# Second 8-expert layer: half A's routing inside attention, and the down product of the 32-expert section one step later

## The diff under test

Attention's batches are no longer a loop: all 16 are written out. In batches 5, 9 and 13 the variance of the quarter that is done is computed. In eight batches (6 to 13) ScalarE normalises two tiles of half A twice, to fp32 and to fp16 rows; GpSimd subtracts to get the low rows; one batch on, TensorE turns both parts through PSUM bank 6, ScalarE copies them to fp16, TensorE multiplies with the router weights in the same bank, and ScalarE copies the logits out. VectorE ranks half A in steps 5 to 7 of batch 14, places it in steps 2 to 5 of batch 15, and computes its expert numbers in step 7. GpSimd issues eight of its scatters between the last batch's masks and the other eight behind them. Chunks 4 and 5 of half B are normalised, turned and scored inside attention's finish; chunks 6 and 7, the placing of half B and its scatters stay behind attention. The placing also copies one PSUM result to SBUF. In `f1` the down product of unit u-2 is done in step u, where that of u-1 was, and the copy, turn and addition of its sum one step later too. Some semaphores and loads are merged.

```diff
         def at_steps(eng, project, step, finish):
             project(0, 0)
-            step(0, 0, True, False, False)
-            step(1, 1, True, True, False)
-            for b in range(2, 6):
-                step(b, b % 2, True, True, True)
-            with eng.Fori(3, BATCH // 2 - 1) as j:
-                step(j * 2, 0, True, True, True)
-                step(j * 2 + 1, 1, True, True, True)
-            step(BATCH - 2, 0, True, True, True)
-            step(BATCH - 1, 1, False, True, True)
+            for b in range(BATCH):
+                step(b, b % 2, b + 1 < BATCH, b > 0, b > 1)
             finish(BATCH - 1, 1)
+
+        PREPARE_FROM, WINDOW_FROM, PIECES = 6, 7, BATCH // 2
+        WINDOW_AT, PREPARE_AT = 3, 5
+        def window(b, h):
+            return b - WINDOW_FROM if h == WINDOW_AT and 0 <= b - WINDOW_FROM < PIECES else None
+        def prepared(b, h):
+            return b - PREPARE_FROM if h == PREPARE_AT and 0 <= b - PREPARE_FROM < PIECES else None
...
+            def early_turn(b, i):
+                pe.wait_ge(S("at_qk"), (b + 1) * 4 + 1)
+                pe.wait_ge(S("ea_lo"), i + 1)
+                for k in range(BATCH_T):
+                    row = rows[:, 2 * i + k, :]
+                    pe.matmul(PS[:, 6, k * P:(k + 1) * P], row[:, 0:P], ident16[:, :], start=True, stop=True)
+                    ins = pe.matmul(PS[:, 6, SEQ + k * P:SEQ + (k + 1) * P], row[:, P:2 * P], ident16[:, :], start=True, stop=True)
+                ins.then_inc(S("ea_xT"), 1)
+            def early_logits(i):
+                pe.wait_ge(S("ea_x"), i + 1)
+                for k in range(BATCH_T):
+                    ps, tk = PS[:, 6, k * E0:(k + 1) * E0], slice(k * P, (k + 1) * P)
+                    pe.matmul(ps, piece_x(i, 0)[:, tk], hi["wr"][:, :], start=True, stop=False)
+                    pe.matmul(ps, piece_x(i, 1)[:, tk], hi["wr"][:, :], start=False, stop=False)
+                    ins = pe.matmul(ps, piece_x(i, 0)[:, tk], lo["wr"][:, :], start=False, stop=True)
+                ins.then_inc(S("ea_logits"), 1)
...
                     if mixing:
                         scores_t(b - 1, h)
+                    i = window(b, h - 1)
+                    if i is not None:
+                        early_logits(i)
                     scores(b, p, h)
+                    i = window(b, h)
+                    if i is not None:
+                        early_turn(b, i)
+                    if b == BATCH - 1 and h == 1:
+                        pe.wait_ge(S("at_v"), BATCH)
+                        f0_route_pe(pe, 2, 6, SEQ)
...
                     if more and h in PROJECT_AT:
+                        i = window(b, h - 1)
+                        if i is not None:
+                            pe.wait_ge(S("ea_lg"), i + 1)
                         project(b + 1, PROJECT_AT[h])
...
+            def prepare(i):
+                act.wait_ge(S("ea_nmr"), i // (PIECES // 2) + 1)
+                if i > 1:
+                    act.wait_ge(S("ea_lo"), i - 1)
+                for k in (2 * i, 2 * i + 1):
+                    act.activation(xn[:, 1, k % 4, :], X[:, k, :], ACT.Identity, bias=nmr[:, k:k + 1], scale=rstd[:, k:k + 1])
+                for k in (2 * i, 2 * i + 1):
+                    ins = act.activation(rows[:, k, 0:P], X[:, k, :], ACT.Identity, bias=nmr[:, k:k + 1], scale=rstd[:, k:k + 1])
+                ins.then_inc(S("ea_xn"), 1)
+            def early_x(i):
+                act.wait_ge(S("ea_xT"), i + 1)
+                act.activation(XH[:, i % 2 * 2 * SEQ:(i % 2 + 1) * 2 * SEQ], PS[:, 6, :], ACT.Copy).then_inc(S("ea_x"), 1)
+            def early_lg(i):
+                act.wait_ge(S("ea_logits"), i + 1)
+                act.activation(lg_raw[:, 2 * i:2 * i + 2, :], PS[:, 6, 0:BATCH_T * E0].rearrange("p (k e) -> p k e", e=E0),
+                               ACT.Copy).then_inc(S("ea_lg"), 1)
...
+                elif b == BATCH - 1:
+                    if h == 0:
+                        g.wait_ge(S("f0_pos"), 3)
+                        g.wait_ge(S("ea_lo"), PIECES)
+                    f0_scatter(g, 1, h)
+                    if h in (4, 6):
+                        p1_low_rows(g, 1, HALF_C + (h - 4) // 2)
...
+            else:
+                for k in range(HALF_T // 2, HALF_T):
+                    f0_scatter(g, n, k)
+                ln_pool(g, s, PARTS - 1)
+                p1_low_rows(g, n, CHUNKS - 2)
+                p1_low_rows(g, n, CHUNKS - 1)
...
-                if 1 <= u <= UNITS:
-                    down(u - 1)
+                if 2 <= u <= UNITS + 1:
+                    down(u - 2)
                 if 0 <= u + 2 < UNITS:
                     ups(u + 2)
-                if u > U1 and u % U1 == 2:
+                if u > U1 and u % U1 == 3:
                     by_token(u // U1 - 1)
```

## The program it belongs to

```python
x = x + 0.5 * ffn8(layernorm(x))     # 8 experts, the best one per token, 128 -> 512 -> 128, exact gelu
x = x + attention(layernorm(x))      # 16 heads of 8, causal softmax
x = x + 0.5 * ffn8(layernorm(x))     # the same weights again
x = x + 0.5 * ffn32(layernorm(x))    # 32 experts of 128 -> 64 -> 128, 6 of 40 per token
x = x + linear_attention(layernorm(x))
x = x + 0.5 * ffn32(layernorm(x))

def ffn8(x, wr, br, w1, b1, w2, b2):
    scores = einsum('bsh,he->bse', x, wr) + br
    expert_id = argmax(scores, axis=-1)
    h = gelu(einsum('bsh,ehf->ebsf', x, w1) + b1[:, None, None, :], approximate=False)
    y = einsum('ebsf,efh->ebsh', h, w2) + b2[:, None, None, :]
    return einsum('ebsh,bse->bsh', y, one_hot(expert_id, 8))
```

## Where the time went without the edit

| | |
|---|---|
| median of 3 runs | 1374.27 us (1374.03 to 1376.91) |
| the profiled execution | 1374.73 us, span 1373.0 us |
| TensorE matmul busy | 1155.6 us (84%) |
| VectorE busy | 1037.5 us (76%) |
| ScalarE busy | 700.3 us (51%) |
| GpSimd busy | 678.3 us (49%) |
| last step of attention's residual | 554.09 us |
| first product of the second 8-expert layer's experts on the chain of waits | 609.05 us |
| first product of the section `f1` on it | 746.05 us |

### Profiler output for the unedited kernel

One profiled execution on the slowest core, in us unless ns is written; L12 is line 12 of the kernel. 1 busy time (PEld: TensorE's weight loads), 2 busy tenths in 40 slices (PEclk: granted clock), 3 DMA queues, 4 the chain that ended last, 5 costly groups with the idle time before them and its releaser, 6 DMA issues.

```text
span 1373.0 us, 28055 instructions
## 1 busy us (share of the span) xinstructions
PE 1155.6 (84%) x9480; PEld 684.1 (50%) x9480; DVE 1037.5 (76%) x2493; ACT 700.3 (51%) x1208; POOL 678.3 (49%) x821
## 2 busy tenths in 40 slices
PE   1179976988999997339996889999999999999998
PEld 1167753565666564237773335444454444545443
DVE  6755665788888884655555888888988988888885
ACT  2234441545555554224333556757666576666664
POOL 5750421753333334370142975656655566565664
PEclk9999995889999997559997999999999999999999
DMA  8331220100000000033112533333333333334453
GB/s 246 127 100 48 81 69 1 27 6 1 2 0 0 0 1 1 10 91 109 40 49 63 138 98 104 117 103 109 117 116 110 107 111 120 107 111 114 128 137 103
DMA packets 90739, 107.15 MB, mean 78 GB/s; under 512 B 13806, under 2 KB 54512, under 8 KB 89980
## 3 DMA queue, kind: packets, MB, share of 16 engines
q1 hardware_dynamic: 85944, 93.51, 23.2%
q0 software_dynamic: 4096, 8.40, 2.2%
q10 hardware_dynamic: 580, 3.68, 0.8%
HBM read 88.76 MB, written 16.78 MB: 77 GB/s over the span
## 4 chain that ended last, share of the span: by engine, by line
PE 48%; issue 18%; DVE 18%; POOL 10%; ACT 4%; DMA 1%; POOLq 0%; SPq 0%; DVEq 0%; ACTq 0%
PE PS L1081 5%; PE PS L1082 5%; PE PS L1083 5%; POOL R L1659 4%; PE PS L591 3%; PE PS L579 3%; PE PS L1104 2%; PE PS L1106 2%; PE PS L1105 2%; PE PS L575 2%; DVE R L1220 2%; PE PS L581 2%; POOL R L1161 2%; PE PS L580 2%; PE PS L593 2%
## 5 line engine op out<-in xcount | busy, mean ns | idle before, releaser
L1161 POOL TENSOR_TENSOR R<-R 128x512 f16<-128x512 f32 x256 | 297.8, 1164 | 219.7 <-ACT R L1146 219.0
L1146 ACT ACTIVATE R<-R 128x512 f16<-128x512 f32 x256 | 160.6, 627 | 154.7 <-DVE R L1220 154.6
L1208 DVE SCALAR_TENSOR_TENSOR PS<-PS,R 128x512 f32<-128x512 f32 x256 | 177.4, 693 | 78.2 <-PE PS L1083 57.7
L1140 ACT ACTIVATE R<-PS 128x512 f32<-128x512 f32 x256 | 150.5, 588 | 59.1 <-PE PS L1083 57.2
L1220 DVE TENSOR_TENSOR R<-PS,R 128x512 f32<-128x512 f32 x256 | 174.3, 681 | 5.2 <-POOL R L1161 2.0
L1474 ACT ACTIVATE R<-PS 128x768 f32<-128x768 f32 x128 | 103.5, 809 | 55.9 <-PE PS L1357 54.1
L492 POOL DMA_INDIRECT R<-sorted_y,pos x64 | 64.3, 1004 | 129.3 <-DMA sorted_y<-R 115.1
L646 ACT ACTIVATE R<-PS 128x512 f32<-128x512 f32 x96 | 57.3, 597 | 133.8 <-PE PS L581 122.9
L1656 POOL TENSOR_TENSOR carrier<-minus_half 128x1 f32<-128x1 f32 x128 | 25.5, 199 | 195.7 <-ACT R L1474 195.4
L687 DVE CAST R<-R 128x512 f16<-128x512 f32 x96 | 47.7, 497 | 92.4 <-PE PS L593 84.8
L1104 PE MATMUL PS<-R,wd_hi 128*128 128x512 f16 x256 | 98.0, 383 | 21.9 <-POOL R L1161 20.4
(11 more groups left out here) (290 smaller groups left out, 3182.1 us busy)
## 6 DMA issues: line engine op xcount, KB each, us to landing
R<-routed SPq DMA_DIRECT2D x512, 128.0 KB, 3.0
R<-sorted_x SPq DMA_DIRECT2D x12, 512.0 KB, 5.6
sorted_y<-R SPq DMA_DIRECT2D x24, 256.0 KB, 2.3
R<-in_w SPq DMA_DIRECT2D x2, 2048.0 KB, 10.0
sorted_x<-zeros SPq DMA_DIRECT2D x12, 256.0 KB, 4.5
X<-in_x SPq DMA_DIRECT2D x4, 512.0 KB, 4.8
out<-X SPq DMA_DIRECT2D x8, 256.0 KB, 3.3
sorted_x<-R,pos POOLq DMA_INDIRECT x64
```

The source lines that it names most:

```text
L1140: act.activation(gate[:, u % G_BUF, :], PS[:, u % 2, :], ACT.Silu, scale=INV_A).then_inc(S("f1_act"), 1)
L1146: act.activation(h_hi[:, (u - 1) % H_BUF, :], t2[:, (u - 1) % 2, :], ACT.Copy).then_inc(S("f1_hi"), 1)
L1161: g.tensor_tensor(h_lo[:, u % H_BUF, :], t2[:, u % 2, :], h_hi[:, u % H_BUF, :], ALU.subtract).then_inc(S("f1_lo"), 1)
L1208: v.scalar_tensor_tensor(PS[:, 2 + b, :], PS[:, 2 + b, :], INV_A, gate[:, u % G_BUF, :], ALU.mult, ALU.mult)\
```

## Forecast, written ahead of the run

It took the serial preamble before the second 8-expert layer's experts and a nearly full attention (TensorE busy 109.11 of 120 us) as what matters. -31 + 15 + 5 + 5 - 9 = -15 us gave 1359 us, range 1341 to 1374.

## Measured

Change in run time: -1.3%.

The changed kernel takes 1357.22 us (median of 4, 1355.22 to 1359.93) against 1375.54 us for the kernel before: a ratio of 0.9868, 95% interval 0.9846 to 0.9891, so 18.3 us less. A reciprocal of VectorE closes each attention batch; it comes in the steps of the batch behind, so the distance between two of them is the time of one batch. The profiled execution took 1357.48 us, its span 1355.7 us against 1373.0.

A forecast was written before the change was run, and what follows sets the result against it.

The forecast's parts named there:

- The preamble shrinks by 31 us: Between attention and the second 8-expert layer's experts: half A's preamble goes, 27 us gained, or 31 with the finish unstretched.
- Each of eight batches costs 1.8 us, 15 us in all: Eight attention batches: ScalarE normalisations and copies, small matmuls and two extra PSUM bank turns add 1.8 us each, 15 us.
- Ranking inside the last two batches costs 5 us: Attention's last two batches: ranking inside them adds 5 us.
- The finish grows by 5 us because of the scatters: Attention's finish: scatters between the last masks stretch it by about 5 us.
- The later down product gives 9 us, out of at most 20.4 us of waiting for GpSimd's low halves: Down product one step later: removes at most TensorE's 20.4 us wait; some becomes waits for VectorE, so 9 us gained.
- strongest case against the change: Attention and down product: bank turns and ScalarE insertions stall TensorE fully, 28 us; sum +10, 1384 us; slower by over 0.2% 0.12.

## Review

### Why the prediction was right in its sum, and where its terms were off

The main cause of the 18.3 us is two gains that hardly touch each other. Moving half A's routing into attention cut the way from attention's last reciprocal to the first expert product of the second 8-expert layer from 58.25 to 26.02 us, and the stretches ahead of it gave 26.1 us of that back; 6 us stayed in the traces, and 9.8 us in the median times of a kernel with this part alone (1365.42 against 1375.17 us). Doing the down product one unit later cut the section of the 32-expert layers from 627.1 to 615.4 us; alone it took the kernel before to 1363.79 us, 11.4 us less. The two parts alone sum to 21.2 us; the 3 us over 18.3 lie in attention, which took 4 us less with the same instructions in the kernel with the routing alone, for a reason that stays open.

- *The preamble shrinks by 31 us.* Right: 32.2 us. The wait for half A's scatters and the load of its sorted rows is gone, and one serial pass of half B is left. That it goes by half B's placing and not by half A's scatters was shown by the reverse: with all 16 scatters behind the last masks, the power of the last variance waited for them in GpSimd's queue, and the same way took 34.45 us.
- *Each of eight batches costs 1.8 us, 15 us in all.* Near in size: 1.57 us (20.40 against 18.83) in seven steady batches, 11.0 us, and 1.5 us in batch 14 (19.9 us without the turns, 21.3 with them at the same clock), 12.5 us in all. Wrong in one of its grounds: it charged ScalarE's normalisations. Without two of the four the period did not fall (20.50 us); without the turns through the shared PSUM bank, their copies and the router products it fell to 18.93. Per batch TensorE's busy time rose from about 17.1 us (109.11 of 120 us, times 18.83) to 17.96 us, and the rest, 0.7 us, is idle, so matmuls and waiting each took about half.
- *Ranking inside the last two batches costs 5 us.* This term was mis-sized: batches 14 and 15 grew by 3.9 and 4.6 us, 7.0 us without the turns of batch 14. About 0.9 us of batch 14 is its lower granted clock (0.92). The placing in batch 15 is the larger part, as VectorE is busy 18.74 of 20.80 us there; the granted clock may have a part in it (0.74, against 0.91 in that batch before, and 19.98 us at 0.82 in the kernel with the scatters moved). Repeating instructions of some 1.9 us per batch lengthened both by 2.2 us, so that work is paid for in full.
- *The finish grows by 5 us because of the scatters.* It grew by 4.5 us, of which 2.5 went away with the scatters; the forecast left out the turns of chunks 4 and 5, which fit the rest and were not tested alone.
- *The later down product gives 9 us, out of at most 20.4 us of waiting for GpSimd's low halves.* Its size was 11.4 and 11.3 us in two pairs of kernels, and the bound was read from a column that hides short pauses. Counted from start to start, the pauses ahead of the down products were 30.8 us and fell to 3.0, while those ahead of the gate and up products rose from 8.8 to 27.4. In the table of waits the same change looks like 2 us (20.4 to 1.9 us, and 4.6 to 21.1). About 3.5 of the 11.4 us come from one pass, in which a multiply of VectorE that started beside GpSimd's instructions took 3.64 us before and 1.64 us after; a wait of TensorE and 1.7 us of products at half the clock followed. In a kernel with the late down product and ranking partly tripled that multiply took 5.42 us, and the pass 42.9 us instead of 39.6. So 8 us belong to the order itself, and the 3.5 us depend on how VectorE and GpSimd happen to meet there.

Terms of -31, +15, +5, +5 and -9 met -32.2, +12.5, +7.0, +4.5 and -11.7, with 2.7 us of growth in stretches that the forecast left alone (2.1 of it ahead of the steady batches). The misses partly cancelled, so that 1359 came so near 1357.22 is in part luck.

The forecast's strongest case against the change, 28 us for the bank's turns and the rest at 3.5 us per batch, didn't come, since a steady batch lost 1.57 us.

### What to carry to other kernels

Work that is hidden in a stretch where the leading engine is over 90% busy may be mostly paid for: here 26 of 32 us came back, and only the difference is the gain. So price the host stretch by the instructions that land on its fullest engine and its most shared bank; four more instructions per batch on ScalarE, which was busy 56% of the time, cost at most 0.10 us. A consumer that waits for the slowest link of a chain once per step can be moved one step later when its buffers allow it; count what it can bring from the distances between starts, not from the idle column. Late in a stage, an engine's queue order can matter more than its load: eight more scatters ahead of one small power made the way to the experts 8.4 us longer. And before a slow stretch is put down to the clock, look at what TensorE waited for just ahead of it.

### What the runs showed of the hardware

A VectorE instruction can be held up beside GpSimd. The multiply of 128x160 fp32 in the routing took 0.31 to 0.33 us wherever it started with GpSimd idle in the traces of the kernel before, of the changed kernel and of that with the ranking partly tripled, and 3.64 and 5.42 us where it started inside a run of GpSimd instructions that followed each other without a pause; in these two cases it ended 0.2 us behind the last of them (803.28 and 803.10 us, 802.12 and 801.93 us). Inside such a run it could also come through sooner, while GpSimd went on (1.64 us in the changed kernel). What the two engines share isn't shown by any run.

TensorE's granted clock decides some microseconds at places that the program doesn't name. In batch 14 the changed kernel took 22.2 us, and the kernel with its scatters moved behind the last masks, which has the same instructions there, 21.3 us at a granted clock of 1.00; in the first the granted clock was near its half level, 1.2 GHz, for most of the 4 us from 525 us:

```profile
525.00:529.00 4.00, 4.00 (x42) 2.26 (x42) 3.58 (x11) 0.60 (x1) 0.00 (x0) 0.57 0.01 4
```

while just ahead of it, from 521 to 525 us at full clock, TensorE had been busy 2.74 of 4.00 us, with one wait of 1.23 us at its end.

```profile
521.00:525.00 4.00, 2.74 (x41) 1.37 (x34) 3.35 (x10) 2.55 (x4) 1.55 (x4) 1.00 0.00 0
```

The Trainium skill (TensorE: Matmul & The Clock Gate, What's actually happening) says that a gate passes only some of the clock's pulses, according to how busy the array has been recently, and that the full rate comes with activity. The traces agree as far as they go: granted clock 1.00 in the steady batches with TensorE busy 106.00 of 120.60 us, and 0.50 from 576.9 us, where it was busy 7.32 of 26.00 us:

```profile
576.90:602.90 26.00, 7.32 (x56) 5.14 (x57) 14.40 (x52) 4.65 (x8) 12.11 (x13) 0.50 0.29 81
```

The same kernel differs from run to run by up to 4.7 us (1355.22 to 1359.93), while the steady batches of one trace repeat within 0.02 us. Why identical attention code came out 4 us apart in two kernels stays open; the clock's steps fall at other moments in each trace, and no run held the clock fixed.

The Trainium skill (Perfetto Trace Analysis, Tensor Engine Instruction) says that the end of a TensorE instruction in a profile is an estimate from its size and not a measurement. That is in line with 0.38 us long products that start 0.21 to 0.22 us apart, which is why short pauses didn't show as idle time.
